# Attention statistics in pairs of 64-column tiles, x ahead of the weights, and tiled matmuls gathered into fewer visits

**Profile.** One profiled execution on the slowest core, in us unless ns is written; L12 is line 12 of the kernel. 1 busy time (PEld: TensorE's weight loads), 2 busy tenths in 40 slices (PEclk: granted clock), 3 DMA queues, 4 the chain that ended last, 5 costly groups with the idle time before them and its releaser, 6 DMA issues.

```text
span 895.5 us, 12658 instructions; the slowest of 8 cores (894.1 to 895.5 us)
## 1 busy us (share of the span) xinstructions
PE 875.7 (98%) x4345; PEld 391.4 (44%) x4345; DVE 421.0 (47%) x624; ACT 264.8 (30%) x400; POOL 273.7 (31%) x223
## 2 busy tenths in 40 slices
PE   3999999999999999999999999999999999999998
PEld 0444444444444444444444444444444444444443
DVE  2333334223321556636636654673664565362275
ACT  3577321421112523320421422143052133203100
POOL 2556520000000571361444246045344413610000
PEclk9999999999999999999999999999999999999999
DMA  8999969058052000130012013002201301100103
GB/s 250 308 337 344 328 170 153 1 94 141 1 142 94 1 1 1 48 140 3 14 75 100 1 48 142 1 25 90 76 1 71 117 1 48 49 0 24 71 1 94
DMA packets 14605, 80.72 MB, mean 90 GB/s; under 512 B 2896, under 2 KB 3536, under 8 KB 8528
## 3 DMA queue, kind: packets, MB, share of 16 engines
q1 hardware_dynamic: 12816, 68.87, 21.9%
q0 software_dynamic: 1728, 11.04, 7.5%
HBM read 74.17 MB, written 16.78 MB: 102 GB/s over the span
## 4 chain that ended last, share of the span: by engine, by line
PE 97%; DMA 2%; SPq 0%; DVE 0%; ACT 0%; POOL 0%; issue 0%; DVEq 0%; ACTq 0%; POOLq 0%
PE pb L516 25%; PE pb L480 25%; PE pb L386 20%; PE pb L563 11%; PE pb L341 5%; PE pb L330 2%; DMA AvFI<-xT 2%; PE pb L542 2%; PE pb L325 2%; PE pb L496 1%; PE pb L490 1%; PE pb L570 1%; PE pb L524 1%; PE pb L555 1%; PE pb L312 0%; POOL x L1117 0%
## 5 line engine op out<-in xcount | busy, mean ns | idle before, releaser
L1014 ACT ACTIVATE hsb<-pb,r1bS 128x512 bf16<-128x512 f32 x128 | 87.9, 687 | 217.3 <-PE pb L480 217.2
L516 PE MATMUL pb<-yn,AvFI 128*128 128x512 bf16 x512 | 121.0, 379 | 0.0
L516 PE MATMUL pb<-yn,R1Tb 128*128 128x512 bf16 x512 | 120.9, 379 | 0.0
L480 PE MATMUL pb<-yn,AhF 128*128 128x512 bf16 x512 | 120.3, 379 | 0.4 <-ACT hsb L1014 0.3
L480 PE MATMUL pb<-yn,AhI 128*128 128x512 bf16 x512 | 120.5, 379 | 0.0
L563 PE MATMUL pb<-P,UO 128*128 128x512 bf16 x448 | 106.1, 380 | 0.0
L850 DVE TENSOR_TENSOR ybuf<-ybuf,pb 128x512 f32<-128x512 f32 x60 | 40.9, 685 | 129.9 <-PE pb L563 125.4
L778 DVE TENSOR_TENSOR_SCAN cumS<-onesCol,carry,pb 128x512 f32<-128x512 f32 x56 | 71.7, 1280 | 56.9 <-PE pb L516 56.9
L1181 POOL TENSOR_TENSOR yn<-ybuf,accM 128x512 bf16<-128x512 f32 x56 | 68.9, 1270 | 79.4 <-ACT accM L1033 73.1
L1185 POOL TENSOR_TENSOR yn<-yn,ssb 128x512 bf16<-128x512 bf16 x56 | 63.0, 1164 | 45.2 <-ACT ssb L1001 45.2
L480 PEld LDWEIGHTS pb<-yn,AhI 128*128 128x128 bf16 x512 | 50.0, 98 | 60.4 <-issue 0.5
(11 more groups left out here) (189 smaller groups left out, 932.4 us busy)
## 6 DMA issues: line engine op xcount, KB each, us to landing
ybuf<-xT SPq DMA_DIRECT2D x8, 2048.0 KB, 9.1
outT<-ybuf SPq DMA_DIRECT2D x28, 512.0 KB, 2.6
AhI<-xT SPq DMA_DIRECT2D x6, 1024.0 KB, 20.4
AvFI<-xT SPq DMA_DIRECT2D x5, 1024.0 KB, 14.9
AhF<-xT SPq DMA_DIRECT2D x5, 1024.0 KB, 16.9
AvFI<-R1T SPq DMA_DIRECT2D x4, 1024.0 KB, 16.6
AvFI<-U SPq DMA_DIRECT2D x2, 1024.0 KB, 18.7
AhF<-U SPq DMA_DIRECT2D x2, 1024.0 KB, 16.9
```

What stands on the lines that cost most here:

```text
L480: i = e.matmul(bank[n % 2], w[:, c * D + jc * 128:c * D + (jc + 1) * 128], rch(yn[s % 2], c), start=(c == 0), stop=(c == NCH - 1))
L516: i = e.matmul(bank[k], w[:, c * KR + (kc % 4) * 128:c * KR + (kc % 4 + 1) * 128], rch(yn[s % 2], c), start=(c == 0), stop=(c == NCH - 1))
L1014: e.activation(hsb[n % 6], bank[n % 2], AF.Gelu, bias=r1bS[:, k % 8:k % 8 + 1]).then_inc(S["gelu"], 1)
```

**Old kernel.**

| what | value |
|---|---|
| time, median of 3 (lowest to highest) | 897.28 us (896.96 to 897.39) |
| profiled execution: its own time; span of its slowest core | 897.0 us; 895.5 us |
| spans of the 8 cores | 894.1 to 895.5 us |
| busy, share of the span: TensorE, VectorE, ScalarE, GpSimd | 98%, 47%, 30%, 31% |
| start of the first query matmul (L341) | 25.34 us |
| statistics matmuls of the first 4 x and 8 squares (start) | 1.87 us and 3.42 us |
| one eviction of queries or keys (L675); Ln (L923); Exp (L927) | 0.69; 0.72; 0.63 us |
| DMA, 60 to 90 us and 90 to 120 us | 343 and 327 GB/s |
| waits of TensorE: weights' mean on VectorE; x on GpSimd; gram on VectorE | 10.7 us (once); 3.9 us (2 times); 1.0 us (once) |

**Reference program.**

```python
# x: (8, 4096, 1024); 8 heads of 16; K = 8 experts, R = 64; alpha a scalar
def attn(x):                      # of layernorm(x)
    xn = x * rsqrt(mean(x * x) + 1e-6) * norm_weight
    q, k, v = split(xn @ w_qkv.T)              # each (n, 128)
    q, k = l2norm over n(q) * exp(temperature), l2norm over n(k)
    A = softmax(q^T k)                          # 16 x 16 per head
    return (A v) @ w_out.T
def branch(Q, K, V, W, U, b):
    prod = (Q V) * cumsum(K W, over tokens)     # K x R columns
    h = gelu(Q @ router_w1.T + router_b1)
    weights = softmax(h @ router_w2.T + router_b2 + expert_bias)
    return ((prod * weights) U + weights b) / n_valid
def ffn(x):                       # of layernorm(x)
    Q, K = x @ W_Q.T, x @ W_K.T
    invQ, invK = Q @ W_inv.T, K @ W_inv.T
    return (branch(Q, K, V_fwd, W_fwd, U_fwd, b_fwd)
            + alpha * branch(invQ, invK, W_inv_exp, V_inv, U_inv, b_inv)) @ W_O.T
x = x + attn(layernorm(x))
x = x + ffn(layernorm(x))
```

**Change tried.** Statistics: negid and invd are used with 64 columns each, side by side, writing the two halves of one bank; the squares therefore come before any of a tile's sums, and the last quarter of them moves from ScalarE to VectorE. Variance and scale are computed on 64 partitions, and the last Exp is written twice. Queries use banks 2 to 5 in place of 4 and 5. ScalarE takes the norm of the queries before Ln. x is loaded ahead of the attention weights and of U and W_O; U is stored by halves. In the main loop the outputs are made four at a time with their bias last, the logits of the first three quarters follow the bias, and the buffers of gelu go from six to eight. VectorE sums both halves of the squares ahead of the outputs.

```diff
...
     ysq0 = at("ysq0", [128, NCH * TILE], BF16, 80 * KB)
-    hsb = [at(f"hsb{i}", [128, TILE], BF16, (80 + i) * KB) for i in range(6)]
+    hsb = [at(f"hsb{i}", [128, TILE], BF16, (80 + i if i < 6 else 94 + i) * KB) for i in range(8)]
     lgsb = at("lgsb", [128, TILE], F32, 46 * KB)
...
         def a_stats(t):
-            b0 = 2 * (t % 2)
+            b = t % 2
             if t >= 2:
                 e.wait_ge(S["a_var"], t - 1)
             for c in range(NCH):
                 if c % 4 == 0:
+                    e.wait_ge(S["a_sq"], 2 * t + c // 4 + 1)
                     cast("x", t, c // 4)
-                i = e.matmul(bank[b0], negid, rch(x16[t % 3], c), start=(c == 0), stop=(c == NCH - 1))
-            i.then_inc(S["a_negm"], 1)
-            for c in range(NCH):
-                if c % 4 == 0:
-                    e.wait_ge(S["a_sq"], 2 * t + c // 4 + 1)
-                i = e.matmul(bank[b0 + 1], invd, rch(xsq, c), start=(c == 0), stop=(c == NCH - 1))
+                if c == 6:
+                    e.wait_ge(S["a_sqv"], t + 1)
+                e.matmul(bank[b][0:64, :], negid[:, 0:64], rch(x16[t % 3], c), start=(c == 0),
+                         stop=(c == NCH - 1), tile_position=(0, 0))
+                i = e.matmul(bank[b][64:128, :], invd[:, 0:64], rch(xsq, c), start=(c == 0),
+                             stop=(c == NCH - 1), tile_position=(0, 64))
             i.then_inc(S["a_msq"], 1)
         def a_qkv(t):
             for oc in range(3):
                 g = 3 * t + oc
-                if g >= 2:
-                    e.wait_ge(S["a_ev"], g - 1)
+                if g >= 4:
+                    e.wait_ge(S["a_ev"], g - 3)
                 for c in range(NCH):
                     if g == 0:
                         e.wait_ge(S["wq_c"], c + 1)
-                    i = e.matmul(bank[4 + g % 2], wqc[:, c * 384 + oc * 128:c * 384 + (oc + 1) * 128],
+                    i = e.matmul(bank[2 + g % 4], wqc[:, c * 384 + oc * 128:c * 384 + (oc + 1) * 128],
                                  rch(x16[t % 3], c), start=(c == 0), stop=(c == NCH - 1))
...
         e.wait_ge(S["consts"], 1)
+        a_stats(0)
         for c in range(NCH):
             e.wait_ge(S["wq_gv" if c < 4 else "wq_ga"], c % 4 + 1)
             i = e.matmul(bank[7][:, 0:384], invd, wqc[:, c * 384:(c + 1) * 384], start=(c == 0),
                          stop=(c == NCH - 1))
         i.then_inc(S["wq_mean"], 1)
-        a_stats(0)
         for t in range(NT):
...
                 if name == "M":
-                    fold_group(FOLD[name] + k, lhs, (k % 8) * 128, rhs, D, (k // 8) * 512)
+                    fold_group(FOLD[name] + k, lhs, D, (k % 8) * 128, rhs, D, (k // 8) * 512)
+                elif name == "UO":
+                    fold_group(FOLD[name] + k, lhs, 512, (k % 8) // 4 * 4096 + (k % 4) * 128,
+                               rhs, 512, (k // 8) * 4096)
                 else:
-                    fold_group(FOLD[name] + k, lhs, (k % 8) * 128, rhs, 512, (k // 8) * 4096)
+                    fold_group(FOLD[name] + k, lhs, D, (k % 8) * 128, rhs, 512, (k // 8) * 4096)
         def fold_narrow(name, lhs, rhs):
             for k in range(NCH):
-                fold_group(FOLD[name] + k, lhs, k * 128, rhs, KR, 0)
+                fold_group(FOLD[name] + k, lhs, D, k * 128, rhs, KR, 0)
         e.wait_ge(S["a_var"], NT)
+        cast("WOT", 1)
+        fold_wide("UO", 0, 4, Ub, WOTb)
         cast("U", 3)
-        cast("WOT", 1)
-        fold_wide("UO", 0, 6, Ub, WOTb)
+        fold_wide("UO", 4, 6, Ub, WOTb)
         e.wait_ge(S["n_rec"], 1)
...
-        def out_bias(s, i):
-            for j in range(4):
-                k = v_bank(vslot(s, "out", 4 * i + j))
-                e.matmul(bank[k], bO[32 * j:32 * j + 32, i * 128:(i + 1) * 128], wfm[32 * j:32 * j + 32, :],
-                         start=True, stop=False, tile_position=(32 * j, 0))
         def out_group(s, dc):
-            k = 3 + vslot(s, "out", dc) % 4
+            k = v_bank(vslot(s, "out", dc))
             for kc in range(NCH):
                 if dc == 0:
                     e.wait_ge(S["v_ev"], vslot(s, "wr", kc) + 1)
-                i = e.matmul(bank[k], UO[:, kc * D + dc * 128:kc * D + (dc + 1) * 128], rch(P2, kc),
-                             start=False, stop=(kc == NCH - 1))
-            i.then_inc(S["v_mm"], 1)
+                e.matmul(bank[k], UO[:, kc * D + dc * 128:kc * D + (dc + 1) * 128], rch(P2, kc),
+                         start=(kc == 0), stop=False)
+        def out_bias(s, i):
+            for j in range(4):
+                k = 3 + vslot(s, "out", 4 * i + j) % 4
+                e.matmul(bank[k], bO[32 * j:32 * j + 32, i * 128:(i + 1) * 128], wfm[32 * j:32 * j + 32, :],
+                         start=False, stop=True, tile_position=(32 * j, 0)).then_inc(S["v_mm"], 1)
...
                     e.wait_ge(S["fold_v"], FOLD["end"] // 2)
-                if jc == 4:
-                    logits(s, 0)
                 if s >= 1 and jc in SPREAD_AT:
                     e.wait_ge(S["wfm"], s)
                     spread(s - 1, SPREAD_AT[jc])
                 if more:
                     for k in PROJ_AT[jc]:
                         proj(s + 1, k)
-            for jc in range(NCH):
+            for half in range(2):
                 if s >= 1:
-                    if jc % 4 == 0:
-                        out_bias(s - 1, jc // 4)
-                    out_group(s - 1, jc)
-                h_group(s, 1, jc)
-                if jc == 0:
-                    logits(s, 1)
-                if jc == 4:
-                    logits(s, 2)
-                if more and jc == 3:
-                    mean(s + 1)
-                if more and jc == 5:
-                    squares(s + 1)
+                    for dc in range(4 * half, 4 * half + 4):
+                        out_group(s - 1, dc)
+                    out_bias(s - 1, half)
+                    for b in ((0, 1), (2,))[half]:
+                        logits(s, b)
+                for jc in range(4 * half, 4 * half + 4):
+                    h_group(s, 1, jc)
+                    if s == 0 and jc % 4 == 0:
+                        for b in ((0, 1), (2,))[half]:
+                            logits(s, b)
+                    if more and jc == 3:
+                        mean(s + 1)
+                    if more and jc == 5:
+                        squares(s + 1)
             for kc in range(NCH):
...
         i.then_inc(S["consts"], 1)
+        def a_sq_tail(t):
+            e.wait_ge(S["st_cast"], PIECE[("x", t, 1)] + 1)
+            if t >= 1:
+                e.wait_ge(S["a_msq"], t)
+            part = slice(6 * TILE, NCH * TILE)
+            e.tensor_mul(xsq[:, part], x16[t % 3][:, part], x16[t % 3][:, part]).then_inc(S["a_sqv"], 1)
+        a_sq_tail(0)
         e.wait_ge(S["ld_gamma"], 16)
...
                 e.wait_ge(S["a_ln"], t)
-            e.tensor_sub(varb, bank[2 * (t % 2) + 1], m2b).then_inc(S["a_var"], 1)
+            e.tensor_sub(varb[64:128, :], bank[t % 2][64:128, :], m2b[64:128, :]).then_inc(S["a_var"], 1)
         def a_qkv(t):
-            e.wait_ge(S["a_s"], t + 1)
+            e.wait_ge(S["a_s"], 2 * (t + 1))
             for oc in range(3):
...
         a_var(0)
+        a_sq_tail(1)
         for t in range(NT):
             a_qkv(t)
             if t + 1 < NT:
                 a_var(t + 1)
             a_trs(t)
+            if t + 2 < NT:
+                a_sq_tail(t + 2)
...
                         residual(s + 1, p)
+            if more:
+                add_squares(s + 1, 0)
+                add_squares(s + 1, 1)
             for dc in range(NCH):
                 if s >= 1:
                     output(s - 1, dc)
-                if more and dc < 2:
-                    add_squares(s + 1, dc)
-                if more and dc == 2:
+                if more and dc == 3:
                     split_squares(s + 1)
...
                     e.wait_ge(S[f"st_in{h}"], 16)
-                    e.activation(xsq[:, h * 2048:(h + 1) * 2048], stage[h], AF.Square).then_inc(S["a_sq"], 1)
+                    e.activation(xsq[:, h * 2048:2048 + h * 1024], stage[h][:, 0:2048 - h * 1024],
+                                 AF.Square).then_inc(S["a_sq"], 1)
                     continue
                 e.wait_ge(S["st_cast"], PIECE[("x", t, h)] + 1)
                 if t >= 1 and h == 0:
                     e.wait_ge(S["a_msq"], t)
-                part = slice(h * 2048, (h + 1) * 2048)
+                part = slice(h * 2048, 2048 + h * 1024)
                 e.activation(xsq[:, part], x16[t % 3][:, part], AF.Square).then_inc(S["a_sq"], 1)
         def a_mean_square(t):
-            e.wait_ge(S["a_negm"], t + 1)
+            e.wait_ge(S["a_msq"], t + 1)
             if t >= 1:
-                e.wait_ge(S["a_s"], t)
-            e.activation(m2b, bank[2 * (t % 2)], AF.Square).then_inc(S["a_m2"], 1)
+                e.wait_ge(S["a_s"], 2 * t)
```

(69 more changed lines are left out.)

**Effect.** The kernel needs nearly the same time, 0.47% less.

The changed kernel takes 893.13 us (892.91 to 893.64), against 897.34 us for the kernel before beside it: a ratio of 0.9953, interval 0.9941 to 0.9965. That is 4.2 us less, where some 16 us were forecast.

A forecast was written before the change was run, and what follows sets the result against it. The prediction took TensorE to bound the kernel, at 97% of the chain that ended last. Its terms, 13.8 - 1.7 + 4 + 2 - 1.5 = 16.6 us saved, gave 881 us, range 875 to 888.

The forecast's parts named there:

- statistics in pairs: Attention pass: 64 negid and 64 invd matmuls run as 64 side-by-side pairs on two 64-column halves, saving 13.8 us.
- visits to tiled matmuls: Attention pass: each visit costs about 0.2 us beyond its streaming, so eight new ones give back 1.7 us.
- 1.5 us for ScalarE: Attention pass: ScalarE's chain of about 7 us against some 8 us of TensorE a tile may take back 1.5 us.
- 4 us in the main loop: Main loop: tiled visits per steady tile fall from eight to five, saving about 4 us, perhaps 3 if side-by-side kinds drain.
- 2 us at the start: Kernel start: with x first, statistics run while weights arrive; eight weight corrections pace the first queries; 2 us gained.
- waits on the weights of the folds: Folds: their weights come later but x comes earlier; no wait on them expected.
- the case for the other side: Whole kernel: pairs run serially, losing 13.8 us; ScalarE and late U and W_O cost 10 us; about 901 us; slower, chance 0.05.

**Why the prediction was wrong.**

**What was forecast.** 881 us (875 to 888), from 13.8 us for statistics in pairs, less 1.7 us for the visits to tiled matmuls and 1.5 us for ScalarE, 4 us in the main loop and 2 us at the start; and nothing for waits on the weights of the folds. Measured were 893.13 us against 897.34 us.

**The main cause.** The attention pass did end 9.28 us earlier (88.44 against 97.72 us), but 8.72 of these came back in the fold that follows, because a 64 KB load that the change had not moved now came too late. The attention mask is issued behind the last staged weight at 101.3 us and landed 17.6 us later, at 118.9 us. VectorE stood 11.65 us for it; behind the mask in its program stands the eviction that frees a bank of the fold; so TensorE stood 6.1 us, and worked at a granted clock of 0.50 for the 5 us after it. With the mask alone loaded early, the kernel took 890.47 us: TensorE then stood 4.2 us for the attention's output weights, which also come late. With both loaded early, in buffers that are free by then, and nothing else changed, the kernel took 884.68 us, 8.45 us less than the change as it is and inside the forecast range. The same loads in the kernel before gave 897.79 us against 897.02 us, no gain.

**The step that failed.** The prediction put waits on loads at nothing: it said that x comes earlier, that it expected no wait on the weights of the folds, and stopped there. For the large weights that holds: with the two small loads out of the way the fold of W_Q and R1 started at 118.19 us without a wait. What was not looked at were the small loads behind them. In the program they also wait for the attention pass, because they share a buffer with x, but that is not what held them: the last query matmul had ended by 86.4 us, and the mask was issued at 101.3 us, right behind the last staged weight. The last staged weight landed at 116.6 us before and at 117.9 us after: the transfers (330 GB/s from 101.3 to 118.9 us) ended no sooner for an attention pass that ended 9 us sooner. In the kernel before, on the slowest core, the mask landed 0.5 us ahead of its use (116.7 against 117.2 us), so TensorE's list of waits showed nothing. VectorE's list on five of the other cores did name the mask, with 0.5 to 2.8 us.

A smaller slip is in the case for the other side, that the pairs run one after the other and ScalarE and late loads cost 10 us: 4 + 2 us gained, less 1.7 us for the visits and these 10 us, end at about 903 us and not at 901 us.

**Pairs of 64-column tiles: right.** They do run side by side. The kernel after, the first pairs of one tile, the first matmul of the fifth pair, and ScalarE's squares for them in two parts (start, us):

```profile
38.35 0.38 PE L325 MATMUL pb<-x,negid 128*64 128x512 bf16 x1
38.35 0.40 PE L327 MATMUL pb<-xsq,invd 128*64 128x512 bf16 x1
38.56 0.38 PE L325 MATMUL pb<-x,negid 128*64 128x512 bf16 x1
...
39.29 0.38 PE L325 MATMUL pb<-x,negid 128*64 128x512 bf16 x1
```

```profile
36.19 1.91 ACT L928 ACTIVATE xsq<-x 128x2048 bf16<-128x2048 bf16 x1
...
38.00 1.04 ACT L928 ACTIVATE xsq<-x 128x1024 bf16<-128x1024 bf16 x1
```

A pair costs 0.21 us, as one matmul did. A tile of the pass went from 9.30 us (39.94 to 49.24, statistics to statistics) to 8.02 us (38.35 to 46.37). The forecast for a tile was 1.5 us less, or 1.3 us with the allowance for ScalarE; 1.28 us were measured. The rest goes into the gaps around the pairs: 0.2 us more ahead of the first one, 0.1 us between the fourth and the fifth. ScalarE has a part in both, although the list of waits names none: the first and the fifth pair wait for its two parts of the squares, which end at 38.10 and 39.04 us, and begin 0.25 us after them. In the seven tiles after the first, on all eight cores, the first pair begins 0.25 to 0.26 us after the first part. So the allowance for ScalarE was right in kind. How much of the first gap is ScalarE's and how much the change of tiles, no run separates. Nor did any run have the pairs alone.

**The start: 2 us forecast, and 1.3 us for the first tile's pairs on top; 0.26 us measured.** This is the second term that failed. The second tile's statistics begin at 30.38 us, against 30.64 before; over the eight cores the two kernels do not differ (29.05 to 30.73 against 29.21 to 30.64 us). The queries did start earlier, at 21.75 and not at 25.34 us, but their 24 matmuls took 8.49 us and not 5.3:

```profile
20.99 4.29 DVE L665 SCALAR_TENSOR_TENSOR wqc<-wqf,gammaS,pb 128x384 bf16<-128x384 f32 x8 [4.12 <-PE pb L366]
...
21.75 8.49 PE L339 MATMUL pb<-x,wqc 128*128 128x512 bf16 x24 [0.87 <-DVE wqc L665]
...
26.10 0.72 ACT L938 ACTIVATE m2b<-varb,epsA 64x512 f32<-64x512 f32 x1 [5.22 <-DVE varb L674]
...
28.21 1.91 ACT L928 ACTIVATE xsq<-x 128x2048 bf16<-128x2048 bf16 x1
```

x went ahead of the attention weights, whose corrections on VectorE began at 20.99 us and not at 14.82 us. They now pace the first eight query matmuls, as forecast, and the next four still ran 0.43 us apart. But faster queries would not have helped, which the prediction did not see: VectorE makes the first tile's variance behind those corrections, ScalarE stood 5.22 us for it, and so its squares for the second tile were ready only at 30.12 us, 0.26 us ahead of the first pair. With the two small loads early, the 24 query matmuls took 7.52 us, and TensorE then waited for these squares:

```profile
PE pb L325 <- ACT xsq L928: 1.1, 1, 1.1
```

The attention pass as a whole so gained 9.28 us, of 12.6 forecast.

**Main loop: 4 us forecast, perhaps 3; 3.25 us by the traces, 3.1 us with the main loop's edits alone (893.88 against 897.02 us).** The lower figure was the right one, for the reason that was given beside it: bias and logits that stand together are two kinds of tiles, and TensorE still loses time between them. The kernel after:

```profile
361.37 7.07 PE L558 MATMUL pb<-P,UO 128*128 128x512 bf16 x32
368.37 0.40 PE L565 MATMUL pb<-wfm,bO 32*128 32x512 bf16 x4
368.69 0.61 PE L492 MATMUL pb<-hsb,R2b 128*32 128x512 bf16 x8
369.24 7.08 PE L482 MATMUL pb<-yn,AhI 128*128 128x512 bf16 x32
```

From 361.37 to 369.24 us are 7.87 us; 32 matmuls at 0.216, four bias matmuls side by side (0.21) and two sets of logits (0.43) make 7.55. Three changes of the tiles thus cost 0.32 us, 0.1 each. A steady tile had 16 of them and has 12: 4 x 0.1 us x 7 tiles is about 3 us. The Trainium skill, "TensorEngine Tiling (Array Packing)", Key Properties, says that changing the tiling mode drains TensorE; the trace agrees, with 0.1 us a change.

**The sum.** 9.28 from the attention pass, less 8.72 in the fold, and 3.25 in the main loop make 3.81 us, which is the difference of the two spans (895.5 and 891.7 us). With the two small loads early nothing comes back in the fold: the pass then gained 8.89 us and the main loop 3.24 us, and the 3.7 us by which 884.68 us still lie above 881 us are, by their size, what is missing at the start (3.0 us) and in the main loop (0.8 us).

**What to carry to other kernels.**

A stage made shorter pulls every later use forward, but a load that stands at the end of a full queue does not move with it. Before forecasting such a gain, list every transfer, small ones above all, that lands within the gain ahead of its first use, and see whether its issue moves too. A load that lands just in time does not show in the list of waits of the core and the engine that one happens to read; issue plus time to landing, against the first use, shows it, and so can the other cores. And where the order of loads is changed, follow the whole chain behind the load that now comes later: here the weights' corrections held up the variance, and with it ScalarE, more than they held up the queries.

**What the runs showed of the hardware.**

- In these runs a load's time to land went by what stood ahead of it and not by its size. The 64 KB mask took 17.6 us when it was issued at 101.3 us behind the staged weights, with the DMA engines 95 to 101% busy by stretch, and landed 1 us after the last of them (117.9 and 118.9 us). Issued at 25.3 us, behind the small constants, it took 6.5 us and landed 0.4 us after the last of those, while another 64 KB load of the same run (`identf`), issued at 8.1 us behind x, took 21.8 us and landed 0.2 us after that x. The Trainium skill, "DMA: Bandwidth & Descriptors", Queues, rings and completion order, says that each engine takes a ring's descriptors in order; the trace agrees, with the mask landing 1 us after the transfer issued just before it.
- A short stall cost more than itself. The kernel after, by stretch around its 6.1 us wait (columns as above):

```profile
106.00:115.00 9.00, 9.00 (x42) 4.04 (x42) 1.04 (x2) 0.85 (x2) 5.45 (x4) 1.00 1.01 344
115.00:121.00 6.00, 0.13 (x1) 0.00 (x0) 1.89 (x3) 0.45 (x1) 4.13 (x3) 0.88 0.96 327
121.00:126.00 5.00, 4.79 (x60) 2.31 (x64) 2.21 (x6) 2.39 (x4) 0.00 (x0) 0.50 0.46 98
```

The granted clock was 1.00 ahead of the wait and 0.50 behind it, 1.2 of 2.4 GHz; the last group of the fold and the bias fold took 5.31 us (121.21 to 126.52) where the kernel before needs 1.73 + 1.01 us, so 2.6 of the 8.7 us came with the lower clock. The Trainium skill, "TensorE: Matmul & The Clock Gate", Part 1, names these two levels, with the lower one after idling; the trace agrees.
- At the start the column of the granted clock reads 1.00, but matmuls of 512 columns stand 0.43 us apart, twice the later pace. The trace's records of the granted clock begin only at 25.18 us in the kernel before and at 27.45 us in the kernel after, with a first record at full clock, and that is where the spacing falls from 0.43 to 0.216 us. So the 1.00 ahead of it stands for no record. That the clock was at its lower level there is read from the spacing alone.
